# Pairwise feature products: tiles of 128 batch rows, 31,744-byte stores and eight tiles of x held

### Which function is being tuned?

```python
B, F, E = 2048, 32, 64                    # r_x: (2048, 32, 64) float32, L0_rec_W: (64, 64) float32
i_idx, j_idx = jnp.triu_indices(32, k=1)  # 496 pairs i < j
xw = jnp.einsum('bfe,ed->bfd', x, W)
return xw[:, i_idx, :] * x[:, j_idx, :]   # (2048, 496, 64) float32
```

### What was edited?

A tile is now 128 batch rows, one in each partition, and there are 16 tiles. The 496 pairs are cut into 4 chunks of 124 pairs; a chunk of a row is 31,744 B and contiguous in DRAM, and a store moves 128 such runs, 4.06 MB. `out_ring` has 4 slots of one chunk, again 124 KiB a partition together. A load brings two tiles: each partition gets two neighbouring rows of the batch, 16,384 B and contiguous in DRAM, and a tile is row r of each partition. So neighbouring partitions of a store lie 253,952 B apart in DRAM, where they lay 126,976 B apart before. `x_sb` has 4 buffers of such a load, so eight tiles of the new size are held, and all four are loaded at the start. The loads into buffer 0 are in two halves of 8,192 B a partition. The later loads come after the stores of the second tile of a pair. The early store of half a chunk is gone. PE works on groups of four features of one row, and waits for W ahead of everything else. SP, ACT and DVE are written out over the 16 tiles; PE has a loop over laps of eight tiles.

```diff
-GROUP = 2
-SLOTS = 8
-CUTS = (0, 8, 16, 32)
+XBUFS = 4
+GROUP = 4
+CHUNKS = 4
+XW_PRIME = 4
...
-    x_tiles = x.rearrange("(t r p) f e -> t p r f e", p=LANES, r=ROWS)
-    out_tiles = out.rearrange("(t r p) q e -> t p r (q e)", p=LANES, r=ROWS)
+    x_loads = x.rearrange("(g p r) f e -> g p r f e", p=LANES, r=ROWS)
+    out_tiles = out.rearrange("(g p r) q e -> g r p (q e)", p=LANES, r=ROWS)
...
-        x_sb = [sb(f"x_sb{n}", [LANES, ROWS, F, E]) for n in range(2)]
-        xw_sb = [sb(f"xw_sb{n}", [LANES, ROWS, F, E]) for n in range(2)]
-        out_ring = [sb(f"out_ring{n}", [LANES, ROWS, CHUNK * E]) for n in range(SLOTS)]
+        x_sb = [sb(f"x_sb{n}", [LANES, ROWS, F, E]) for n in range(XBUFS)]
+        xw_sb = [sb(f"xw_sb{n}", [LANES, F, E]) for n in range(2)]
+        out_ring = [sb(f"out_ring{n}", [LANES, CHUNK * E]) for n in range(CHUNKS)]
...
+            def load(g):
+                buf = g % XBUFS
+                if buf == 0:
+                    for r in range(ROWS):
+                        sp.dma_start(x_sb[0][:, r], x_loads[g, :, r]).then_inc(x_landed[0][r], 16)
+                else:
+                    sp.dma_start(x_sb[buf][:], x_loads[g]).then_inc(x_landed[buf][0], 16)
+
+            for g in range(XBUFS):
+                load(g)
+
+            for t in range(TILES):
+                g, r = divmod(t, ROWS)
                 for c in range(CHUNKS):
+                    sp.wait_ge(chunk_ready, t * CHUNKS + c + 1)
+                    sp.dma_start(out_tiles[g, r, :, c * CHUNK * E:(c + 1) * CHUNK * E],
+                                 out_ring[c][:]).then_inc(stored[c], 16)
+
+                if r == ROWS - 1 and g + XBUFS < LOADS:
+                    load(g + XBUFS)
...
+            pe.wait_ge(identity_ready, 1)
+            pe.wait_ge(W_landed, 32)
+            with pe.Fori(0, TILES // LAP) as k:
+                for buf in range(XBUFS):
                     for r in range(ROWS):
+                        t = k * LAP + (buf * ROWS + r)
+                        if r < len(x_landed[buf]):
+                            pe.wait_ge(x_landed[buf][r], 16 * (k + 1))
+                        transpose_group(buf, r, 0)
+                        for g in range(GROUPS):
+                            if g + 1 < GROUPS:
+                                transpose_group(buf, r, g + 1)
+                            project_group(t, g)
...
+            for t in range(TILES):
+                load, r = divmod(t, ROWS)
+                buf = load % XBUFS
                 for c in range(CHUNKS):
+                    if t > 0:
+
+                        dve.wait_ge(stored[c], 16 * t)
+                    slot = out_ring[c][:].rearrange("p (q e) -> p q e", e=E)
                     for i, j, n, place in chunks[c]:
+                        if i == 0 and r < len(x_landed[buf]):
+                            dve.wait_ge(x_landed[buf][r], 16 * (load // XBUFS + 1))
                         if i % GROUP == 0 and j == i + 1:
+                            dve.wait_ge(xw_copied, XW_PRIME + 2 * (t * GROUPS + i // GROUP + 1))
+                        last = nc.vector.tensor_tensor(
+                            slot[:, place:place + n, :], xw_sb[t % 2][:, i:i + 1, :].to_broadcast([LANES, n, E]),
+                            x_sb[buf][:, r, j:j + n, :], ALU.mult)
                     last.then_inc(chunk_ready, 1)
```

More of the change, by code:

```diff
@@ L87, in pairwise_interaction_kernel @@
         identity_ready = sem("identity_ready")
-        x_landed = [[sem(f"x_landed{n}_{part}") for part in range(PARTS)] for n in range(2)]
+        x_landed = [[sem(f"x_landed{n}_{r}") for r in range(ROWS if n == 0 else 1)] for n in range(XBUFS)]
         transposed = sem("transposed")
@@ L147, in _ @@
+            for slot in range(CHUNKS):
+                sp.wait_ge(stored[slot], 16 * TILES)
         @block.tensor
         def _(pe):
[L149 to L156, removed]
-                    for r in range(ROWS):
[L158 to L179, removed]
@@ new lines, in transpose_group, with project_group @@
+            def transpose_group(buf, r, g):
+                for m in range(HALF):
+                    f = g * GROUP + 2 * m
+                    two = x_sb[buf][:, r, f:f + 2, :].rearrange("p f e -> p (f e)")
+                    last = nc.tensor.transpose(xT_ps[g % 2][:, m, :], two, identity[:])
+                last.then_inc(transposed, 1)
+            def project_group(t, g):
+                pe.wait_ge(xT_copied, t * GROUPS + g + 1)
+                pe.wait_ge(xw_copied, XW_PRIME + 2 * (t * GROUPS + g - 1))
+                for m in range(HALF):
+                    for odd in range(2):
+                        rows = slice(odd * E, (odd + 1) * E)
+                        last = nc.tensor.matmul(xw_ps[g % 2][odd][:, m, :], xT_sb[g % 2][rows, m, :], W_sb[rows, :],
+                                                start=True, stop=True)
+                last.then_inc(projected, 1)
@@ new lines, in _, with copy_xT, copy_xw @@
+        @block.scalar
+        def _(act):
+            def copy_xT(t, g):
+                act.wait_ge(transposed, t * GROUPS + g + 1)
+                nc.scalar.copy(xT_sb[g % 2][:], xT_ps[g % 2][:]).then_inc(xT_copied, 1)
+            def copy_xw(t, g):
+                act.wait_ge(projected, t * GROUPS + g + 1)
+                for odd in range(2):
+                    nc.scalar.copy(xw_sb[t % 2][:, g * GROUP + odd:(g + 1) * GROUP:2, :],
+                                   xw_ps[g % 2][odd]).then_inc(xw_copied, 1)
+            for odd in range(2):
+                act.dma_start(W_sb[odd * E:(odd + 1) * E, :], W).then_inc(W_landed, 16)
+            act.sem_inc(xw_copied, XW_PRIME)
+            for t in range(TILES):
+                copy_xT(t, 0)
+                if t >= 2:
+                    act.wait_ge(chunk_ready, (t - 1) * CHUNKS)
@@ L180, in tile @@
                 for g in range(GROUPS):
                     if g + 1 < GROUPS:
[L182 to L226, removed]
@@ L228, in _ @@
+                        copy_xT(t, g + 1)
+                    copy_xw(t, g)
         @block.vector
         def _(dve):
[L230 to L236, removed]
-                        x_sb[buf][:, :, j:j + n, :], ALU.mult)
-                for c in range(CHUNKS):
-                    if not (first and c < SLOTS):
-                        dve.wait_ge(stored[c % SLOTS], 16 * (t * LAPS + c // SLOTS))
-                    if first and c == SLOTS:
-                        dve.wait_ge(early_stored, 16)
-                    slot = out_ring[c % SLOTS][:].rearrange("p r (q e) -> p r q e", e=E)
+            for t in range(TILES):
+                load, r = divmod(t, ROWS)
+                buf = load % XBUFS
+                for c in range(CHUNKS):
+                    if t > 0:
+                        dve.wait_ge(stored[c], 16 * t)
+                    slot = out_ring[c][:].rearrange("p (q e) -> p q e", e=E)
@@ L247, in tile @@
                     for i, j, n, place in chunks[c]:
+                        if i == 0 and r < len(x_landed[buf]):
+                            dve.wait_ge(x_landed[buf][r], 16 * (load // XBUFS + 1))
                         if i % GROUP == 0 and j == i + 1:
-                            dve.wait_ge(xw_copied, 2 * (t * GROUPS + i // GROUP + 1))
-                        if i == 0:
-                            for part in range(PARTS):
-                                dve.wait_ge(x_landed[buf][part], 16 * (k + 1))
-                                if first or part == PARTS - 1:
-                                    n = CUTS[part + 1] - j
-                                    last = multiply(slot, i, j, n, place)
-                                    j, place = j + n, place + n
-                                    if first and part == PARTS - 2:
-                                        last.then_inc(early_ready, 1)
-                        else:
-                            last = multiply(slot, i, j, n, place)
@@ L263, in tile @@
-                    last.then_inc(chunk_ready, 1)
-            for buf in range(2):
-                tile(0, buf, first=buf == 0)
-            with dve.Fori(1, TILES // 2) as k:
-                for buf in range(2):
-                    tile(k, buf, first=False)
+                            dve.wait_ge(xw_copied, XW_PRIME + 2 * (t * GROUPS + i // GROUP + 1))
+                        last = nc.vector.tensor_tensor(
+                            slot[:, place:place + n, :], xw_sb[t % 2][:, i:i + 1, :].to_broadcast([LANES, n, E]),
+                            x_sb[buf][:, r, j:j + n, :], ALU.mult)
```

59 lines of the change are left out of this document (12 added, 47 removed).

### What does the profiler show before the change?

The page is one execution under the profiler, slowest core; times in us unless marked ns, Lnnn a source line. Parts: engine busy times, 40 slices in busy tenths (PEclk is TensorE's granted clock), DMA queues, the critical chain, the costliest instruction groups (busy, mean ns, idle before and its releaser), DMA issues.

```text
span 670.0 us, 4192 instructions
## 1 busy us (share of the span) xinstructions
PE 211.4 (32%) x1280; PEld 157.1 (23%) x1280; DVE 562.1 (84%) x362; ACT 104.6 (16%) x385; POOL 0.7 (0%) x6
## 2 busy tenths in 40 slices
PE   6995019400193001930029300392003910000000
PEld 4773017300173001720017200271002710000000
DVE  4999999999869997699977999779996899999800
ACT  3442004200042000410014100141001410000000
POOL 0000000000000000000000000000000000000000
DMA  8999999999999999999999999999999999999998
GB/s 318 422 416 419 418 360 427 425 427 429 381 426 426 426 429 373 426 428 428 427 382 428 426 429 427 382 427 427 429 425 396 428 426 428 425 420 419 419 420 342
DMA packets 41787, 277.00 MB, mean 413 GB/s; under 512 B 2608, under 2 KB 2608, under 8 KB 41776
## 3 DMA queue, kind: packets, MB, share of 16 engines
q1 hardware_dynamic: 41616, 276.83, 100.1%
q10 hardware_dynamic: 160, 0.03, 0.0%
HBM read 16.81 MB, written 260.05 MB: 413 GB/s over the span
## 4 chain that ended last, share of the span: by engine, by line
DMA 38%; SPq 29%; DVE 25%; issue 2%; DVEq 0%; PE 0%; ACTq 0%; ACT 0%
DMA out_dram<-out_ring 37%; DVE out_ring L234 25%; SPq L118 20%; SPq L112 8%; DMA W_sb<-in_W_dram 1%; DVEq L60 0%; SPq L117 0%; PE xw_bank L174 0%; ACTq L221 0%; ACT xw_sb L208 0%; SPq L136 0%; DVEq L250 0%; DVEq L267 0%; DVEq L242 0%; DVEq L254 0%
## 5 line engine op out<-in xcount | busy, mean ns | idle before, releaser
L234 DVE TENSOR_TENSOR out_ring<-xw_sb,x_sb 128x384 f32<-128x384 f32 (+11 forms) x362 | 562.1, 1615 | 73.6 <-DMA out_dram<-out_ring 64.3
L161 PE MATMUL xT_ps<-identity,x_sb 128*128 128x128 f32 x256 | 85.8, 444 | 325.7 <-DMA x_sb<-in_x_dram 325.7
L174 PE MATMUL xw_bank<-W_sb,xT_sb 64*128 64x64 f32 x1024 | 141.1, 430 | 1.9 <-DMA W_sb<-in_W_dram 1.2
L174 PEld LDWEIGHTS xw_bank<-W_sb,xT_sb 64*128 64x128 f32 x1024 | 118.7, 320 | 41.6 <-ACT xw_sb L208 25.4
L161 PEld LDWEIGHTS xT_ps<-identity,x_sb 128*128 128x128 f32 x256 | 38.4, 207 | 340.1 <-DMA x_sb<-in_x_dram 321.6
L202 ACT COPY xT_sb<-xT_ps 128x256 f32<-128x256 f32 x128 | 47.7, 373 | 344.7 <-PE xT_ps L161 344.2
L208 ACT COPY xw_sb<-xw_bank 128x128 f32<-128x128 f32 x256 | 55.6, 269 | 88.2 <-PE xw_bank L174 88.2
L202 ACT ACT_TABLE_LOAD x1 | 1.3, 1283 | 2.0 <-issue 2.0
L104 POOL TENSOR_SCALAR_AFFINE_SELECT identity<-identity 128x128 f32<-128x128 f32 x1 | 0.3, 294 | 0.2 <-POOL identity L102 0.2
L102 POOL MEMSET identity<- 128x128 f32 x1 | 0.2, 205 | 0.3 <-POOLq L279 0.3
L279 POOL MEMSET const-bfloat16-1.0<- 128x1 bf16 x1 | 0.1, 102 | 0.0
## 6 DMA issues: line engine op xcount, KB each, us to landing
out_dram<-out_ring SPq DMA_DIRECT2D x127, 1984.0 KB, 30.5
x_sb<-in_x_dram SPq DMA_DIRECT2D x16, 512.0 KB, 25.5
x_sb<-in_x_dram SPq DMA_DIRECT2D x8, 1024.0 KB, 22.7
out_dram<-out_ring SPq DMA_DIRECT2D x1, 1024.0 KB, 6.3
out_dram<-out_ring SPq DMA_DIRECT2D x1, 960.0 KB, 6.0
W_sb<-in_W_dram ACTq DMA_DIRECT2D x2, 16.0 KB, 5.4
```

Source lines behind the costliest of these rows:

```text
L161: last = nc.tensor.transpose(xT_ps[g % 2][:, r, m, :], two, identity[:])
L174: last = nc.tensor.matmul(xw_ps[g % 2][odd][:, r, m, :], xT_sb[g % 2][rows, r, m, :], W_sb[rows, :], start=True, stop=True)
L234: return nc.vector.tensor_tensor(slot[:, :, place:place + n, :], xw_sb[buf][:, :, i:i + 1, :].to_broadcast([LANES, ROWS, n, E]), x_sb[buf] ...
```

### How long did it take before?

| | before |
|---|---|
| time, median of 3 | 672.33 us |
| span of the profiled execution, first to last instruction | 670.0 us |
| around the span | 2.3 us |
| VectorE busy | 562.1 us (84%) |
| TensorE matmul busy | 211.4 us (32%) |
| ScalarE busy | 104.6 us (16%) |
| moved by DMA | 277.00 MB, mean 413 GB/s |
| HBM read, written | 16.81 MB, 260.05 MB |
| DMA packets | 41,787 |

### What happened to the run time?

Faster: a run takes 2.3% less time than it did.

The changed kernel took 656.55 us (median of 4, 656.40 to 657.06), 0.977 of the kernel before (95% interval 0.9756 to 0.9784). The forecast was 655.2, between 646 and 667. The profiled execution has a span of 654.6 us and took 656.4.

The account below looks back on a forecast made before the run. The prediction took the DMA queue as the bound: 639.7 us of data plus 2.4 loads, 4.7 start, 2.9 slow stretches and 3.2 end make a 652.9 us span, 655.2 us of time. Range: 646 to 667 us.

Parts of the forecast that it names:

- The bound: Whole kernel: the DMA queue limits and VectorE is held back by it, waiting some 40 us for stores after the change.
- Stores: Output stores in 31,744 B runs: 433 GB/s instead of 427, 277.0 MB in 639.7 us, a gain of 9.0 us.
- the middle of two bounds: Store rate: 433 GB/s taken between 427 (no gain) and 439 (line through packet costs).
- the line behind the upper one: Packet cost from two stretches: 36.1 ns for 1,000 B plus 11.1 ns a packet, giving 439 GB/s.
- Loads: Loads between stores: four dips of 0.6 us instead of six of 1.85, 2.4 us instead of 11.1.
- Start: First 20 us: 1.95 + 0.95 + 1.8 = 4.7 us lost, 0.5 more than before.
- W at 10.5 us: At the start W lands at 10.5 us instead of 7.45, leaving a hole of 1.8 us before the first store.
- Slow stretches: Two stretches of stores at 418 and 420 GB/s: their loss kept at 2.9 us.
- End: The last stretch of stores: its loss kept at 3.2 us.
- no gain for a byte: Rival on stores: long runs stay at 427 GB/s, data take 9.0 us more, 664.2 us; chance 0.22.
- The dry start: Rival at the start: W held until x is through, queue runs dry, 11.1 us more, 666.3 us; chance 0.08.
- Rows far apart going slower: Rival on stores: partitions 253,952 B apart in DRAM are slower, 675.3 us at 418 GB/s; chance 0.10.

Follow-up runs that it names:

- the two runs with 15,872 B: Kernel before with chunks of 62 pairs and 4 slots, 665.49 us; kernel after with each store as two DMAs of 15,872 B runs, 660.38 us.
- the first experiment: Kernel after with each store issued as four DMAs of 128 runs of 7,936 B instead of one of 31,744 B; 667.69 us.
- with two tiles: Kernel after without TensorE's and ScalarE's transposes, projections and copies of tiles 2 to 15; 651.31 us.
- the block diagonal W: Kernel after with W twice on the diagonal of a 128x128 zero matrix, one projection and one copy replacing two; 654.35 us, again 654.34.
- doubled projections: Kernel after with every TensorE projection done twice into the same place; 660.70 us.

### Why was the prediction right, and where it was wrong?

- **The bound** was read right: the DMA queue, with VectorE's waits for stores going from 64.3 to 43.7 us (forecast about 40) and its busy time to 570.6 (forecast 578). The 40 does not follow from the terms beside it in the forecast, as 64.3 - 16.2 - 17 is 31. The 182 further products cost 8.5 us and not 16.2; the wait hides either.
- **Stores**: forecast 433 GB/s and 1,173 ns for a packet; measured 433 GB/s from 104 to 172 us, and 844 data packets from 110 to 172 us, 62 x 16 / 844 = 1,175 ns, which is 432 GB/s. The value taken was the middle of two bounds; it hit, but the line behind the upper one gave each packet too high a cost. One packet of 31,744 B against four of 297.4 ns saves 14.2 ns for three packets, 4.7 ns each and not 11.1; the two runs with 15,872 B have 590 ns, again some 5 ns for the one packet saved. The estimate of 3.5 ns from the Trainium skill, "DMA: Bandwidth & Descriptors", section "Why small descriptors are slow", was nearer. The row at 7 to 9 us was a load, a different thing.
- **Loads**: 2.4 forecast, 2.2 measured, for a wrong reason: luck. The dips are not 0.6 each but 1.4 for the first and 0.3 to 0.4 for the others. The step "one DMA in place of three and no runs of 2,048 B" failed: that is worth 0.9 us (3.4 against 2.5), and the stores' runs have most of the rest, beside two loads fewer. What links short stores with a deep dip was not tried. SP's issue of a store takes 4.2 us at the median before, 1.3 in the first experiment (a quarter of the bytes each) and 0.33 after, which fits a queue that is full when the load is to enter it; this is argued only.
- **Start**: 4.7 forecast, 2.6 measured. The step that failed is W at 10.5 us: it landed at 8.15, so VectorE began 3.3 us later (3.1 forecast), the first store was issued at 20.1 and there was no hole. The mechanism is real: with half as much x in the queue the hole was there, and the 666 us expected there from the same figures stand against 666.85 measured.
- **Slow stretches**: kept at 2.9, measured 0.9. They belong to short runs (420 and 419 GB/s again in the first experiment, 432 with long ones); why, no run shows. No reason was given for keeping them, and the 2.0 us hid a third of the miss at the end.
- **End**: kept at 3.2, measured 9.2. This is the step that failed most. "Kept" assumed that the engines' spread at the end does not change. It did: one engine falls behind while TensorE works, by some 0.5 us for a tile, and the time ends with that engine. The runs with less and more work on TensorE show this cause: with two tiles the end loses 5.1 us (9.3 us at 195 GB/s), so 4.1 of the 6.0 us go with the bursts, and 1.9 stay open. By what path TensorE's work reaches one DMA engine, and why the loss adds up here and not before, no run shows. PE was costed at nothing because no engine waits for it, and that was not enough: 5.2 of the 656.55 us are the price of its work and ScalarE's; 4.1 of them come with TensorE's alone.
- **Rivals**: no gain for a byte falls (433 against 427, and the first experiment). The dry start falls for this kernel. Rows far apart going slower falls, by the run with rows as before.

### What carries over to other kernels?

Where a DMA queue is full from start to end, write the time as bytes over the rate of a clean stretch plus what each other stretch loses; longer contiguous runs of stores then raise the rate by little (427 to 433 GB/s) and here gained nearly as much again where loads and stores meet and in the slower stretches. Look at the 16 engines one by one at the end of the run: the last one sets the time, and average shares near 1.00 hide it. Larger pieces need something to keep the queue busy until the first one is ready.

### What was not expected of the hardware?

- One of 16 DMA engines slows by some 4% (about 1,220 ns for a packet of 1,175) while TensorE works. In the kernel after the loss adds up to the end; in the kernel before there are such packets too, and no engine stands out.
- A store cut into DMAs of 15 partitions has packets of up to 5.1 us for 31,744 B.
- The column of TensorE's granted clock (the third number from the end of a stretch) says 1.00 all through the kernels before and after, and the durations contradict it. In the kernel with the block diagonal W the clock changes: at 0.50 (1.2 GHz, the lower of its two levels) a transpose takes 421 ns at the median, at 1.00 (2.4 GHz) 273. In the kernels before and after no transpose takes less than 417 ns, so by these durations TensorE is at the lower level from the first to the last; with two tiles and with doubled projections the median is 421 ns too. The block diagonal W, in bursts of some 9 us with idle time of 26 us and more between them, has it at the upper level for part of each burst, so its 133.1 us are busy time at a mixed clock. VectorE waits for the copies only ahead of its first product there, 11.3 us.

Two stretches of one burst of that kernel, then the transposes of it and of the kernel after (count, shortest, median and longest in ns, first and last start in us):

```profile
118.00:124.00 6.00, 5.96 (x28) 5.96 (x29) 6.00 (x4) 3.52 (x10) 0.00 (x0) 0.50 0.99 429
124.20:127.40 3.20, 2.83 (x21) 2.19 (x19) 3.20 (x3) 1.67 (x5) 0.00 (x0) 1.00 1.08 466
...
L129 PE MATMUL xT_ps<-identity,x_sb x256: 272/273/470, 8.4 to 554.9; 128*128 128x128 f32 x128
...
L127 PE MATMUL xT_ps<-identity,x_sb x256: 417/421/478, 8.5 to 558.6; 128*128 128x128 f32 x128
```
